# The second routed stage by regions, its routing done beside the state space

## The chip, the cores and the metric

The kernel runs on one core of a Trainium2 chip. The metric is the time of one execution on the device, in microseconds (us). The engines are TensorE (PE; its weight loads are listed as PEld), VectorE (DVE), ScalarE (ACT), GpSimd (POOL) and SyncE (SP, which here only issues DMAs).

## The reference, cut to what matters

Four layers follow each other on a float32 array x of 4 batches x 512 tokens x 128 features. Each layer adds its result to x:

```
x = x + attention(layernorm(x))            # 16 heads, causal
x = x + routed_top1(layernorm(x))          # each token goes to 1 of 8 experts
x = x + state_space(layernorm(x))          # 256 inner channels, 16 states, scan over 512 tokens
x = x + routed_top2(layernorm(x))          # each token goes to 2 of 8 experts, weighted by softmax

routed: logits = xn @ router.T;  expert(s) = the largest one (two)
        y = (silu(xn @ gate[e].T) * (xn @ up[e].T)) @ down[e].T      # 352 hidden columns
```

In the state space, each channel and each of the 16 states n runs h = exp(delta*A_n)*h + (delta*x)*B_n over the tokens, and y is the sum over n of C_n*h, plus a skip, projected back to 128 features. Each batch starts from a zero state.

## The kernel before, in words

`program` calls four stages: `attention`, `routed_ffn` with tag f0 (top 1), `state_space`, and `routed_ffn` with tag f1 (top 2). Each stage is a block of five instruction streams, one per engine, written out by hand and joined by semaphores. A block ends when all engines have ended. Tokens lie as 16 groups of 128 (TT = 4 groups per batch).

**routed_ffn** has a head, a tile loop and a tail. Head: each batch is normalised (DVE L793, with its statistics from L98, L101, L109), stored to the DRAM array `tokens` (SP L764), transposed (PE L1012) and multiplied by the router (PE L1021). DVE then picks the experts with a row of small instructions (L803 to L815). Matmuls with bf16 one-hots (L1032, L1035) count how many tokens before each one go to the same expert. From this, the place of every token in a list sorted by expert is worked out (L828 to L837). More one-hot matmuls (L1044) turn that list round, so that it says for each of 23 (f0) or 39 (f1) tiles of 128 rows which tokens it holds. Tile loop: for tile s, POOL gathers 128 rows (`tile_in`, L986, an indirect DMA from `tokens`). PE transposes them (L1052), ACT copies the result (L946), and PE multiplies by gate and up (`gate_up`, L1063). ACT does silu (L952), DVE the product (`hidden`, L897), PE the down projection (L1072), and ACT copies it out (L958). POOL then scatters the 128 rows to the DRAM array `pair_y` (L1000, an indirect DMA). DVE copies the expert's weights into a ring of four ahead of this (`weights`, L890, after it has read the expert's number into a register). The ring of gathered tiles has four slots. Step s of PE is gate_up(s+1), the transpose of s+2, down(s). Tail: `pair_y` is loaded back (SP L774), weighted (ACT L977, DVE L917) and added to x (DVE L923).

**state_space** runs 64 steps i = 16b + n, for batch b and state n. ACT makes the decay (L1450; for i it waits for the scan of i-2), POOL the inflow (L1332; up to 4 ahead), DVE the scan (L1295). PE multiplies the state by the output weights into `z` (L1519). For 9 of 16 steps DVE adds C_n*z to x (L1284, two steps later), and for the others (`BY_ACT`) ACT scales (L1420) and PE sums in `acc` (L1539). DVE adds `acc` to x at n = 1 of the next batch (`residual`, L1250). Beside the steps of batch b, the inputs of batch b+1 are prepared on fixed steps. PE's jobs are in `PE_SIDE` (the number indexes `PREPARE`), ACT's and DVE's in `side`. All these PE jobs use one PSUM bank, `misc`, one after another: `ready_bank` waits until the last user has been emptied. ACT's `b_out` (L1359) copies the rows B_n; SP stores them to DRAM and loads each one back broadcast to 128 partitions (L1204, L1208). So POOL's first inflow of a batch waits for `b_out`, a store and a load. POOL normalises batches 2 and 3 at n = 10 (L1215).

## Time and profile before

| | us |
|---|---|
| median of 3 runs (lowest, highest) | 761.63 (760.00, 763.03) |
| the profiled execution | 761.93 |
| its span, first to last instruction | 760.1 |

| engine | busy, us | share of the span |
|---|---|---|
| PE | 590.9 | 78% |
| PEld | 448.2 | 59% |
| DVE | 503.6 | 66% |
| ACT | 377.4 | 50% |
| POOL | 354.9 | 47% |

In the span, attention ends at about 248 us, the first routed stage at 354, the state space at 594, and the second routed stage at 760. All times in the rows below are counted from the start of the span. A share of the whole span is a mean over these four stages, which have different limits, so it does not say what bounds any of them.

### The profile page before, as it was taken

What the parts mean: (1) busy time and instruction counts of PE and PEld (TensorE: products, weight loads), DVE (VectorE), ACT (ScalarE), POOL (GpSimd) and SP (SyncE); (2) the same over time, 40 slices, a digit from 0 to 9 for tenths busy, and PEclk for the clock granted to TensorE, in tenths of its full rate; (3) what the DMA queues carried; (4) which work ended last, traced back from release to release, by engine and by line L of the source; (5) the groups of instructions that cost most, each with busy time, mean ns of one, the idle gap of its engine ahead of it and who ended that gap; (6) DMA issues with size and microseconds to landing.
All of it is one profiled execution on the core that took longest, in us unless ns stands there. A gap on an engine that the chain in (4) does not pass through costs nothing. (4 is left out here: it accounts for less than half of the span.)

```text
span 760.1 us, 12878 instructions
## 1 busy us (share of the span) xinstructions
PE 590.9 (78%) x4469; PEld 448.2 (59%) x4469; DVE 503.6 (66%) x966; ACT 377.4 (50%) x770; POOL 354.9 (47%) x250
## 2 busy tenths in 40 slices
PE   2288999999997539882879989989978636888880
PEld 0145555556554538771367777777867536877770
DVE  7477778687650665444279889889899585544433
ACT  2124665756564214331769768777756303333332
POOL 6204032040000027773098788777784005777771
PEclk9998999999999559996989999999999657999996
DMA  2704013041000531122132231231330350111115
GB/s 89 198 9 165 3 61 110 3 138 33 3 2 1 184 139 39 45 48 67 57 107 61 81 101 42 89 95 42 113 101 12 99 206 29 49 48 45 46 45 177
DMA packets 43876, 56.63 MB, mean 74 GB/s; under 512 B 5104, under 2 KB 31024, under 8 KB 43824
## 3 DMA queue, kind: packets, MB, share of 16 engines
q1 hardware_dynamic: 38976, 46.57, 19.3%
q0 software_dynamic: 4608, 9.19, 4.5%
q8 instruction: 30, 0.49, 0.3%
q14 instruction: 22, 0.18, 0.1%
q10 hardware_dynamic: 240, 0.20, 0.1%
HBM read 35.81 MB, written 7.34 MB: 57 GB/s over the span
## 5 line engine op out<-in xcount | busy, mean ns | idle before, releaser
L1332 POOL TENSOR_TENSOR m_inflow<-m_dx,m_b_all 128x1024 f32<-128x1024 f32 x64 | 152.1, 2402 | 55.6 <-DVE m_state L1295 21.8
L1295 DVE TENSOR_TENSOR_SCAN m_state<-m_decay,m_inflow 128x1024 f32<-128x1024 f32 x64 | 145.3, 2284 | 18.2 <-POOL m_inflow L1332 7.7
L986 POOL DMA_INDIRECT f_xs<-f_tokens,f_token x62 | 66.5, 1072 | 178.5 <-DVE f_token L867 160.3
L1519 PEld LDWEIGHTS m_z<-pack_later_f,m_state 128*128 128x128 f32 x1024 | 125.4, 195 | 39.0 <-issue 25.1
L1519 PE MATMUL m_z<-pack_later_f,m_state 128*128 128x128 f32 x1024 | 128.2, 279 | 11.8 <-DVE x_sb L1284 6.5
L350 DVE TENSOR_REDUCE a_row_max<-a_mx 128x2 f32<-128x256 f32 (+3 forms) x128 | 102.4, 820 | 47.7 <-PE a_mx L635 47.3
L491 ACT ACTIVATE a_probs<-a_st 128x512 f32<-128x512 f32 x160 | 92.0, 596 | 70.6 <-PE a_st L607 68.4
L1450 ACT ACTIVATE m_decay<-m_rate,m_a_neg 128x511 f32<-128x511 f32 x128 | 83.5, 693 | 21.5 <-DVE m_state L1295 21.2
L1000 POOL DMA_INDIRECT f_pair_y<-f_y,f_pair x62 | 69.4, 1119 | 29.8 <-ACT f_y L958 17.3
L633 PE MATMUL a_mx<-a_KA,a_QA 96*128 96x128 bf16 (+3 forms) x256 | 67.5, 317 | 16.9 <-DMA a_QA<-a_parts 12.8
L897 DVE TENSOR_TENSOR f_hid<-f_sg,f_p_u 128x384 f32<-128x384 f32 x62 | 34.4, 554 | 69.5 <-PE f_p_u L1063 69.5
L605 PE MATMUL a_st<-a_QA,a_KA 99*128 99x512 bf16 (+3 forms) x256 | 67.4, 309 | 6.9 <-ACT a_probs L491 6.7
L890 DVE COPY f_w_now<-f_w_all 128x1152 f32 x62 | 47.9, 773 | 23.6 <-issue 17.1
L234 POOL TENSOR_TENSOR a_rest<-a_feat,a_parts 128x512 f32<-128x512 f32 x12 | 14.4, 1200 | 88.7 <-DVE a_parts L340 88.7
L1063 PE MATMUL f_p_g<-f_xsT,f_w_now 128*128 128x128 f32 x372 | 54.9, 286 | 0.0
L635 PE MATMUL a_mx<-pack_first_bf 128*128 128x128 bf16 x256 | 53.8, 229 | 0.0
L1063 PE MATMUL f_p_u<-f_xsT,f_w_now 128*128 128x128 f32 x372 | 53.4, 282 | 0.0
L1072 PE MATMUL f_p_y<-f_w_now,f_hid 128*128 128x128 f32 x372 | 52.6, 277 | 0.9 <-ACT f_y L958 0.9
L946 ACT COPY f_xsT<-f_p_turn 128x128 f32<-128x128 f32 x62 | 16.5, 266 | 72.3 <-PE f_p_turn L1052 72.3
L1063 PEld LDWEIGHTS f_p_g<-f_xsT,f_w_now 128*128 128x128 f32 x372 | 48.4, 198 | 0.6
L607 PE MATMUL a_st<-pack_first_bf 128*128 128x128 bf16 x256 | 48.7, 224 | 0.0
L1063 PEld LDWEIGHTS f_p_u<-f_xsT,f_w_now 128*128 128x128 f32 x372 | 48.5, 199 | 0.0
(208 smaller groups left out, 963.7 us busy)
## 6 DMA issues: line engine op xcount, KB each, us to landing
m_b_all<-m_b_kept SPq DMA_DIRECT2D x64, 256.0 KB, 3.3
f_w_all<-in_f_w SPq DMA_DIRECT2D x16, 576.0 KB, 7.9
a_QA<-a_parts SPq DMA_DIRECT2D x44, 128.0 KB
a_KA<-a_parts SPq DMA_DIRECT2D x44, 128.0 KB
f_back<-f_pair_y SPq DMA_DIRECT2D x12, 256.0 KB, 4.1
f_tokens<-f_xn SPq DMA_DIRECT2D x8, 256.0 KB, 2.3
x_sb<-in_x SPq DMA_DIRECT2D x4, 256.0 KB, 4.2
out<-x_sb SPq DMA_DIRECT2D x4, 256.0 KB, 2.4
```

The lines of the kernel that those rows point to most:

```text
L350: nc.vector.reduce_max(row_max[:, q % 2, r, 2 * p:2 * p + 2], mx[:, m % 2, :, 0:P * (r + 1)], AX_X).then_inc(mx_read, 1)
L491: nc.scalar.activation(dst, src, ACT.Exp).then_inc(exp_done, 1)
L605: mm(out, KA[0:ROWS + 3, b % 2, h, j * P:(j + 1) * P], QA[0:ROWS + 3, b % 2, h, j * P:S], start=True, stop=False)
L633: mm(mx[:, m % 2, a, 0:P * (r + 1)], QA[0:ROWS, b % 2, h, tiles[r]], KA[0:ROWS, b % 2, h, 0:P * (r + 1)], start=True, stop=False)
L635: last = mm(mx[:, m % 2, a, tiles[r]], ident_b[:], mask_q[:], start=False, stop=True)
L986: nc.gpsimd.indirect_dma_start(xs[:, s % RING, :], None, tokens, bass.IndirectOffsetOnAxis(ap=token[:, s:s + 1], axis=0)).then_inc(xs_in[s ...
L1000: nc.gpsimd.indirect_dma_start(pair_y, bass.IndirectOffsetOnAxis(ap=pair[:, s:s + 1], axis=0), y[:, s % RING, :], None).then_inc(y_out[s % ...
L1063: last = mm(to[:, k, c:c + P], w_now[:, r, w0 + c:w0 + c + P], xsT[:, k, :], start=True, stop=True)
L1295: nc.vector.tensor_tensor_scan(state[:, i % 3, :, :].rearrange("p h t -> p (h t)"), decay[:, i % 2, :, :].rearrange("p h t -> p (h t)"), i ...
L1332: nc.gpsimd.tensor_tensor(inflow[:, k, :, :], dx[:, b % 2, :, :], b_all[:, k, :] .rearrange("p (o t) -> p o t", o=1) .broadcast_to([P, HAL ...
L1450: last = nc.scalar.activation(decay[:, i % 2, half, 1:], rate[:, b % 2, half, 1:], ACT.Exp, scale=a_neg[:, half, n:n + 1])
L1519: last = mm(z[:, i % 2, t * P:(t + 1) * P], state[:, i % 3, half, t * P:(t + 1) * P], w_out[:, half, :], start=(half == 0), stop=(half == ...
```

## The change

The second routed stage no longer gathers. A class `Regions` gives each expert a region of CAP = 2048 rows in a DRAM array `sorted_x`. A row is now 132 floats: 128 features, the pair's number (where its result goes in `pair_y`) and three of padding. Each token's two rows are *scattered* to their place in the region of their expert as soon as their batch is routed; tiles are then plain loads of 128 consecutive rows.

- In the first routed stage, POOL fills the constants ahead of its gathers and SP issues nine DMAs that fill all of `sorted_x` with padding rows, behind the weight loads and ahead of the loads of `pair_y`.
- In `state_space`, batch r (0, 1, 2) is normalised, turned, routed and scattered during batch r+1, on the steps of `ROUTES` (the second number of each pair is for r = 2). Batch 3 is done behind the last step. The scatters, 8 per batch, are one per step on n = 5 to 12 for r = 0 and 1, together behind step 63 for r = 2, and at the end for r = 3. PE's jobs for it take their turns in `misc`. `conv`, `b`, `c` and their ACT jobs move one step later (the first `conv` piece from n = 7 to 8).
- The expert weights of the second stage are loaded by SP on every other step of batch 1.
- DVE normalises batches 2 and 3 for the state space at n = 13 (before: POOL, n = 10).
- `region_tiles` takes the place of the second `routed_ffn`: only the list of tiles is worked out, then the tile loop. There SP loads a tile at a row read from `origin`, and POOL copies the 128 numbers of a tile (`numbers_of`) and issues one scatter per tile. PE, ACT and DVE do in a step what they did before.

In the diff below, a method whose body is left out has its content in a comment. DVE's list of tiles in `region_tiles` is a chain of eleven instructions that ends with `origin`; seven more give the tiles' experts and the pairs' weights.

```diff
-def routed_ffn(nc, x_sb, A, C, tag, top_k, out=None):
+class Regions:
+    def __init__(self, nc, ctx, tag, top_k, C):
...
+        self.NS = (self.KT * P + E * (P - 1)) // P          # 39
+        self.SPARE = E + self.NS - self.KT                  # 15
...
+    def constants(self, pool):
+        nc.gpsimd.memset(self.pad[:], 0.0).then_inc(self.consts_ready, 1)       # [P, 15, 132]
...
+        nc.gpsimd.memset(self.rows[:], 0.0).then_inc(self.consts_ready, 1)      # [P, 2, 2, 4, 132]
...
+    def fill(self, sp):
+        sp.wait_ge(self.consts_ready, 2)
+        for e in range(E):
+            sp.dma_start(self.sorted_x[e * CAP:(e + 1) * CAP, :].rearrange("(k p) d -> p k d", p=P),
+                         self.pad[:, e:e + 1, :].broadcast_to([P, CAP // P, ROW])).then_inc(self.pad_out, 16)
+        sp.dma_start(self.sorted_x[E * CAP:, :]...
...
+    def stats_of(self, dve, b, x_sb, link):       # 4 bn_stats, 4 bn_aggr
+    def std_of(self, act, b):
+        act.wait_ge(self.consts_ready, self.CONSTS)
+        self.nc.scalar.activation(self.table[:], self.eps[:], ACT.Sqrt)
+        act.wait_ge(self.mv_ready, TT * (b + 1))
+        self.nc.scalar.activation(self.std[:], self.mv[:, :, 1], ACT.Sqrt, bias=self.eps[:]).then_inc(self.std_ready, 1)
+    def normalise(self, dve, b, x_sb, link):      # reciprocal, 4 tensor_scalar 128x128, 2 small for the numbers
+    def again(self, act, b):                      # ACT copies the 4 rows for the second choice, 128x512
+    def turn(self, pe, b, out):                   # 4 transposes
+    def turned(self, act, b, bank):               # ACT copies 128x512
+    def logits_of(self, pe, b, out):              # 4 matmuls, 8 columns each
+    def choose(self, dve, b, bank, link):         # 14 instructions on 128x32, 13 of them in a chain
+    def ranks_of(self, pe, b, out):               # 9 bf16 matmuls
+        pe.wait_ge(self.hot_ready, self.top_k * (b + 1))
...
+    def place(self, dve, b, bank, link):          # 5 instructions on up to 128x64
+    def scatter(self, pool, b, v):
...
+        self.nc.gpsimd.indirect_dma_start(self.sorted_x, bass.IndirectOffsetOnAxis(ap=self.pos[:, b, v:v + 1], axis=0),
+                                          self.rows[:, b % 2, k, t, :], None).then_inc(self.rows_out[b % 2], 16)

@@ routed_ffn, SP and POOL
+            R.fill(sp)
...
+            R.constants(pool)

@@ region_tiles (new)
+            sp.wait_ge(origin_ready, 1)
+            for done in R.rows_out:
+                sp.wait_ge(done, 16 * KT // 2)
+            for s in range(NS):
+                row = sp.value_load(origin[0:1, s:s + 1], min_val=0, max_val=E * CAP + (NS - KT - 1) * P)
+                if s >= RING:
+                    sp.wait_ge(xs_psum, s - RING + 1)
+                    sp.wait_ge(pair_ready, s - RING + 1)
+                sp.dma_start(xs[:, s % RING, :], R.sorted_x[bass.ds(row, P), :]).then_inc(xs_in[s % RING], 16)
...
+            link(nc.vector.tensor_tensor_scan(ends[:], tiles[:], tiles[:], 0.0, ALU.add, ALU.bypass))
+            link(nc.vector.tensor_scalar(jump[:], tiles[:], -float(P), float(CAP), ALU.mult, ALU.add))
...
+            nc.vector.tensor_copy(origin[:], origin_f[:]).then_inc(origin_ready, 1)
...
+            for s in range(RING - 1):
+                numbers_of(s)
+            for s in range(NS):
+                if s + RING - 1 < NS:
+                    numbers_of(s + RING - 1)        # waits for the tile; tensor_copy 128x1
+                pool.wait_ge(pair_ready, s + 1)
+                pool.wait_ge(y_ready, s + 1)
+                nc.gpsimd.indirect_dma_start(R.pair_y, ...

@@ state_space
-        PE_SIDE = {0: [0], 1: [1], 2: [2], 3: [3], 4: [4], 5: [5], 6: [6], 7: [7], 9: [8], 11: [9], 12: [10]}
+        PE_SIDE = {0: [0], 1: [1], 2: [2], 3: [3], 4: [4], 5: [5], 6: [6], 8: [7], 10: [8], 12: [9], 13: [10]}
+        ROUTES = {"stats": (2, 2), "std": (4, 5), "normalise": (5, 5), "turn": (7, 6), "turned": (9, 8), "again": (10, 9),
+                  "logits": (14, 7), "choose": (15, 8), "ranks": (15, 8), "place": (16, 10)}
+        SCATTERS = ([DS + 5 + v for v in range(R.KB)], [DS - 1] * R.KB)
...
+                if DS <= i and i % 2 == 0 and (i - DS) // 2 < E:
+                    R.weights(sp, A, (i - DS) // 2)
...
+                if n == 13 and b + 2 < B:                     # DVE
+                    normalise(nc.vector, b + 2)
...
-                if n == 10 and b + 2 < B:                     # POOL
-                    pool.wait_ge(rstd_all, 1)
-                    normalise(nc.gpsimd, b + 2)
...
+                for r in range(B - 1):
+                    for v, at in enumerate(SCATTERS[r == B - 2]):
+                        if i == DS * (r + 1) + at:
+                            R.scatter(pool, r, v)
+            for v in range(R.KB):
+                R.scatter(pool, B - 1, v)
...
-                    6: [(sizes, 1)], 8: [(softs,)], 10: [(convolved, 0)], 12: [(convolved, 1)], 13: [(b_out,)],
-                    14: [(c_out,)]}
+                    6: [(sizes, 1)], 8: [(softs,)], 11: [(convolved, 0)], 13: [(convolved, 1)], 14: [(b_out,)],
+                    15: [(c_out,)]}

@@ program
-        routed_ffn(nc, x_sb, A, C, "f0", 1)
-        state_space(nc, x_sb, C)
-        routed_ffn(nc, x_sb, A, C, "f1", 2, out)
+        R = Regions(nc, ctx, "f1", 2, C)
+        routed_ffn(nc, x_sb, A, C, "f0", 1, R)
+        state_space(nc, x_sb, A, C, R)
+        region_tiles(nc, x_sb, R, out)
```

## Rows read from the trace of the kernel before

**Rows 1.** Busy time by stretch: us, busy per engine (instructions), PEclk, DMA share, GB/s
```profile
372.00:592.00 220.00, 200.14 (x1281) 157.75 (x1279) 189.79 (x221) 155.50 (x298) 165.22 (x75) 0.98 0.26 78
...
593.50:634.60 41.10, 17.51 (x115) 15.61 (x115) 30.02 (x112) 7.93 (x14) 3.06 (x4) 0.54 0.40 144
...
634.60:742.00 107.40, 90.90 (x734) 85.22 (x735) 50.70 (x77) 40.67 (x116) 80.29 (x73) 0.99 0.16 46
...
427.00:482.00 55.00, 52.59 (x330) 40.76 (x329) 48.05 (x56) 41.45 (x79) 43.70 (x21) 0.97 0.24 78
...
262.00:276.00 14.00, 3.63 (x40) 3.25 (x40) 9.59 (x33) 0.60 (x1) 0.00 (x0) 0.50 0.70 286
```

**Rows 2.** Timeline (start us, us, engine, line, what), state space's end, last stage's start
```profile
592.88 0.69 DVE L1250 TENSOR_TENSOR x_sb<-m_acc,x_sb 128x512 f32<-128x512 f32 x1
...
594.37 0.29 DVE L98 BATCH_NORM_STATS2 f_stats<-x_sb 128x6 f32<-128x128 f32 x1
...
596.65 1.11 DVE L793 TENSOR_SCALAR f_xn<-x_sb,f_mv,f_rstd 128x128 f32<-128x128 f32 x4
...
619.10 0.18 DVE L839 TENSOR_SCALAR f_low_i<-f_pos 128x32 int32<-128x32 int32 x1
...
619.31 0.18 DVE L840 CAST f_low<-f_low_i 128x32 f32<-128x32 int32 x1
...
634.88 1.49 PE L1063 MATMUL f_p_g<-f_xsT,f_w_now 128*128 128x128 f32 x6
```

**Rows 3.** Timeline of the tile loop: PE, its last tile, and POOL beside DVE
```profile
641.63 0.83 PE L1063 MATMUL f_p_g<-f_xsT,f_w_now 128*128 128x128 f32 x6
...
643.75 0.83 PE L1063 MATMUL f_p_g<-f_xsT,f_w_now 128*128 128x128 f32 x6
...
681.97 1.38 POOL L1000 DMA_INDIRECT f_pair_y<-f_y,f_pair  x1 [0.30 <-issue]
...
685.33 0.99 POOL L1000 DMA_INDIRECT f_pair_y<-f_y,f_pair  x1 [0.30 <-issue]
...
681.74 0.76 DVE L890 COPY f_w_now<-f_w_all 128x1152 f32 x1 [0.30 <-issue]
...
742.97 0.27 ACT L958 COPY f_y<-f_p_y 128x128 f32<-128x128 f32 x1 [1.09 <-PE f_p_y L1072]
```

**Rows 4.** POOL's instructions by form: count, busy us, mean ns, idle before
```profile
L1000 POOL DMA_INDIRECT f_pair_y<-f_y,f_pair x62 | 69.4, 1119 | 29.8 <-ACT f_y L958 17.3 <-issue 12.5
...
L986 POOL DMA_INDIRECT f_xs<-f_tokens,f_token x62 | 66.5, 1072 | 178.5 <-DVE f_token L867 160.3 <-issue 17.1 <-PE f_p_turn L1052 1.2
...
L1323 POOL TENSOR_SCALAR m_taps<-pack_first_f,pack_later_f 128x128 f32<-128x128 f32 x8 | 4.7, 594 | 8.3 <-POOLq L672 8.3
...
L1632 POOL MEMSET const-float32-1.0<- 128x1 f32 x1 | 0.1, 98 | 0.0
```

**Rows 5.** One tile, f_xs: DMA from issue to landing
```profile
DMA to landing us min/median/max: 2.4/2.7/3.8
```

**Rows 6.** Waits of DVE in batch 1 (427 to 482): us, times, longest
```profile
DVE m_state L1295 <- POOL m_inflow L1332: 2.5, 1, 2.5
...
DVE m_state L1295 <- ACT m_decay L1450: 2.4, 2, 1.3
...
DVE m_xi L1236 <- issue: 1.6, 2, 1.0
```

**Rows 7.** Timeline, ACT's side job and the scan that waits (n = 4, 5)
```profile
449.47 1.28 ACT L1450 ACT_TABLE_LOAD   x1
...
452.15 2.29 DVE L1295 TENSOR_TENSOR_SCAN m_state<-m_decay,m_inflow 128x1024 f32<-128x1024 f32 x1 [2.47 <-POOL m_inflow L1332]
```

**Rows 8.** Timeline, ACT's decay, POOL's inflows and DVE's scans 15 and 16
```profile
426.16 1.28 ACT L1450 ACTIVATE m_decay<-m_rate,m_a_neg 128x511 f32<-128x511 f32 x2
...
430.08 21.10 POOL L1332 TENSOR_TENSOR m_inflow<-m_dx,m_b_all 128x1024 f32<-128x1024 f32 x9 [4.50 <-DMA m_b_all<-m_b_kept]
...
430.84 4.54 DVE L1295 TENSOR_TENSOR_SCAN m_state<-m_decay,m_inflow 128x1024 f32<-128x1024 f32 x2 [1.03 <-ACT m_decay L1450]
```

More of the change, by code:

```diff
@@ L1155, in state_space, with routing @@
                    ("conv", 0), ("conv", 1), ("b", 0), ("c", 0)]
-        PE_SIDE = {0: [0], 1: [1], 2: [2], 3: [3], 4: [4], 5: [5], 6: [6], 7: [7], 9: [8], 11: [9], 12: [10]}
+        PE_SIDE = {0: [0], 1: [1], 2: [2], 3: [3], 4: [4], 5: [5], 6: [6], 8: [7], 10: [8], 12: [9], 13: [10]}
+        ROUTES = {"stats": (2, 2), "std": (4, 5), "normalise": (5, 5), "turn": (7, 6), "turned": (9, 8), "again": (10, 9),
+                  "logits": (14, 7), "choose": (15, 8), "ranks": (15, 8), "place": (16, 10)}
+        PE_ROUTE, LATE = ("turn", "logits", "ranks"), ("ranks",)
+        SCATTERS = ([DS + 5 + v for v in range(R.KB)], [DS - 1] * R.KB)
+        def routing(i, jobs):
+            return [(job, r) for r in range(B - 1) for job in jobs
+                    if i == DS * (r + 1) + ROUTES[job][r == B - 2]]
         banks = [misc] + [decay[:, k, half, :] for k in range(2) for half in range(HALVES)]
@@ L1163, in state_space @@
                 uses += [(*PREPARE[k], b + 1) for k in PE_SIDE.get(n, ())]
+            uses += [(job, 0, r) for job, r in routing(i, PE_ROUTE)]
+        uses += [("turn", 0, B - 1), ("logits", 0, B - 1), ("ranks", 0, B - 1)]
         def by_act(i):
@@ L1193, in emptied @@
                     "x": (xi_ready, HALVES * b + half + 1), "b": (b_copied, b + 1), "c": (c_ready, b + 1),
-                    "delta": (size_ready, HALVES * b + half + 1), "conv": (xc_ready, HALVES * b + half + 1)}[job]
+                    "delta": (size_ready, HALVES * b + half + 1), "conv": (xc_ready, HALVES * b + half + 1),
+                    "turn": (R.xnT_ready, b + 1), "logits": (R.logits_read, b + 1), "ranks": (R.placed, b + 1)}[job]
         block = ctx.enter_context(nc.Block())
@@ L1220, in _ @@
         def _(dve):
+            link = Chain(dve, R.route)
             nc.vector.memset(xi[:, :, 0:DC - 1], 0.0).then_inc(consts_ready, 1)
@@ L1273, in _, with route @@
             side = {6: [(gated, 0)], 7: [(gated, 1)], 10: [(rates,)]}
+            def route(job, b):
+                if job == "stats":
+                    dve.wait_ge(x_done, b + 1)
+                    R.stats_of(dve, b, x_sb, link)
+                elif job == "normalise":
+                    R.normalise(dve, b, x_sb, link)
+                elif job == "choose":
+                    full("logits", 0, b)
+                    R.choose(dve, b, bank("logits", 0, b), link)
+                else:
+                    full("ranks", 0, b)
+                    R.place(dve, b, bank("ranks", 0, b), link)
             def add(i):
@@ L1301, in _ @@
                         job(b + 1, *args)
+                for job, r in routing(i, ("place",)):
+                    route(job, r)
                 if i >= DVE_LAG and (i - DVE_LAG) % DS in BY_DVE:
@@ L1305, in _ @@
                     residual(b - 1)
+                for job, r in routing(i, ("stats", "normalise", "choose")):
+                    route(job, r)
+                if n == 13 and b + 2 < B:
+                    normalise(nc.vector, b + 2)
             for i in range(N_STEPS - DVE_LAG, N_STEPS):
@@ L1309, in _ @@
             residual(B - 1)
+            for job in ("stats", "normalise", "choose", "place"):
+                route(job, B - 1)
         @block.gpsimd
@@ L1455, in _ @@
                         job(b + 1, *args)
+                for job, r in routing(i, ("std", "turned", "again")):
+                    route(job, r)
                 if i >= ACT_LAG and (i - ACT_LAG) % DS in BY_ACT:
@@ L1460, in _ @@
                     scale(i)
+            for job in ("std", "turned", "again"):
+                route(job, B - 1)
         @block.tensor
@@ L1508, in _, with route @@
                 convolve(half, 0, 0, DC)
+            def route(job, b):
+                out = ready_bank(job, 0, b)
+                {"turn": R.turn, "logits": R.logits_of, "ranks": R.ranks_of}[job](pe, b, out).then_inc(misc_full, 1)
             def outputs_of(i):
@@ L1562, in _ @@
                     gather(i)
+            for job in PE_ROUTE:
+                route(job, B - 1)
 def program(nc, A, out):
```

350 lines of the change are left out of this document (340 added, 10 removed).

## The prediction, made before the changed kernel was run

> **What bounds the kernel now.** I read the busy time by stretch first, then the timeline where one stretch ends and the next begins, then the waits inside the two stretches that the change touches. The table by stretch [rows 1] shows the state space at 220 us, the last stage's head at 41.1 and its tile loop at 107.4. In the head DVE is busy for 30.0 of 41.1 us: a chain of small instructions. In the loop PE is busy for 90.9 of 107.4 us, but it isn't the bound. Each tile costs POOL a gather and a scatter, 1.07 + 1.12 us, and a gap of 0.30 behind each [rows 3, 4]. That is 2.79 us a tile, and 39 tiles of it are 109 us, the loop's length. Where gathered tiles lie ready, PE starts one tile every 2.12 us (641.63 to 643.75) [rows 3]. In the state space two engines are nearly full: in the 55 us of batch 1 PE is busy for 52.6 and DVE for 48.1 [rows 1]. DVE's few waits there are 2.5 us at one scan, 2.4 at two others, and 1.6 before the gated products [rows 6].
>
> **Part 1, the last stage's head (less).** Before, the last addition of the state space ends at 593.57 (592.88 + 0.69) and the first gate matmul starts at 634.88: 41.3 us [rows 2]. After, this stretch holds, for batch 3 alone:
> - statistics 1.2, square root 0.4, reciprocal 0.2 and the four subtractions 1.2 (596.65 took 1.11) [rows 2]: 3.0 with the gaps;
> - transposes 1.1, ACT's copy 0.6 (a decay, two passes over 511 columns, took 1.28 [rows 8]), logits 1.3: 3.0;
> - `choose`: 14 instructions on 32 elements. Such a one takes 0.18 and the next starts 0.21 later (619.10 to 619.31) [rows 2]: 3.0;
> - the nine count matmuls 0.8 (0.07 each, and a latency), `place` 1.1: 1.9;
> - eight scatters at 1.10 + 0.30 [rows 3, 4]: 11.2, and 0.4 for the end of the block. The next block's first work waits for them, since a block ends when POOL has ended. (At the end of the state space, 0.4 passed before DVE went on, and 0.8 to the first statistics at 594.37 [rows 2].)
> - the chain to `origin`, 11 instructions of 0.2 to 0.45: 3.5;
> - SP's register read and the load, 0.7 + 2.7, the gathers' median landing [rows 5], then transpose and copy 0.7: 4.1. DVE's way through the experts to the first weights (0.9 + 1.2 + 1.8 us) ends at about the same time, which I bound at 1 us later.
> The sum is 30.1. The gap behind the last scatter isn't waited for, so 29.8. The saving is 11.5 us (bounds 8 to 14: the link between two small instructions could be worth twice its 0.03 to 0.04, and the scatters could go at 0.99).
>
> **Part 2, the tile loop (less).** From the first gate matmul to the last copy (634.88 to 742.97) it takes 108.1 us [rows 2, 3]. After, POOL has one scatter (1.12 + 0.30) and one copy of 128x1 with its gap. The trace has no such copy. A memset of 128x1 takes 0.10 and an operation on 128x128 takes 0.59 [rows 4]; I take 0.10 + 0.30, nearest in size. POOL then needs 1.8 us, less than PE's 2.12. SP's loads need no POOL. A tile's load may start three steps ahead (6.4 us) and lands in 2.4 to 3.8 [rows 5]. So PE sets the pace: the first tile 5.7 us (PE is at half clock after the idle head, as in the 1.49 us of six matmuls at 634.88 against 0.83 at 641.63 [rows 2, 3]), 38 more at 2.15, less 1.6 for the last ones, which have no gate_up: 86 us. The saving is 22 us. The other bound has the longest kind of scatter, 1.45, the large copy and two gaps: 2.64 us a tile, a saving of only 3.5. The tail behind the last copy stays as it is.
>
> In the trace a scatter that started beside DVE's weight copy (681.74, 0.76 us) took 1.38, and one alone 0.99 [rows 3]. This I have in the mean of 1.12. The Trainium skill (SBUF — State Buffer, Who interferes with whom) has a rule that speaks against the change: a GpSimd instruction is blocked completely by a VectorE copy in its two-port mode until that one ends. With every scatter blocked by a whole copy the period would be 0.99 + 0.76 + 0.70 = 2.45 us, and the saving would be 10.6 us. The trace shows 0.39 lost where 0.53 of the copy was still to run, so it agrees in direction. This is one way into the second rival.
>
> **Part 3, the state space (more).** DVE receives, per batch routed inside (three of them), statistics 1.2, reciprocal, four subtractions and numbers 1.5, `choose` 2.9, `place` 1.05: 6.65 us. Batches 2 and 3 of the state space's own norm come on top, 1.1 each. What hides them is read from DVE's waits:
> - The wait of 2.5 at n = 5 is put down to POOL, but POOL's nine inflows from 430.08 on (i = 16 to 24) run to 451.2, so i = 21 was long ready. The scan starts at 452.15, and ACT's decay ended just before: a table load ends at 450.75 and the decay takes 1.3 [rows 6, 7, 8]. It is the second table load in that step. The change adds a third table load, a small activation and the root there: 1.8 us on the path. This hides the statistics.
> - The 1.6 before the gated products hides 1.1 of the 1.5 [rows 6].
> - The norm at n = 13 is hidden by the wait of 1.3 for ACT before scan 14 [rows 6]. If it isn't, it costs 2.2 in all.
> - `choose` at n = 15 has 0.4 of waits to hide in.
> - `b_out` moves one ACT step later: a decay 1.3, a scale 1.0, the conv copy 0.7 and a wait on PE, 3.5 us. POOL's first inflow of the batch already waits 4.5 us for its rows [rows 8]; it ends at 432.4 (430.08 + 2.34) and the scan that needs it, the second of the two at 430.84, starts at 433.1. So 3.5 us come onto the path at the boundary into batch 1. At the next two, `choose` hides all but 0.6.
> For r = 0 and 1: 2 x (1.8 + 0.4 + 2.5 + 1.05 + 0.6) = 12.7. For r = 2 nothing hides it, because the last batch has no side work that DVE waits for: 6.65. With the boundary's 3.5 it is 22.9 us.
> The scatters cost POOL 1.4 per step on eight steps (3.7 with the inflow's 2.34 against the 3.4 of a mean step). Its lead of two to three steps shrinks by at most 5 us and covers this. If the lead is gone, it costs up to 5 a batch. The scatters of r = 2 lie behind the last inflow, beside DVE's last work. ACT's two copies (1.2) fall where it waits for PE. PE gets 2.1 us a batch, and `ranks` waits for `choose` (1.1) with the next z behind it. The eight weight loads are on the queue of the b_all loads, which have three steps of slack. Nothing for these. Bounds for the whole part: 12 (waits absorb 10 more) and 34 (PE's one-bank handshakes pass each delay on).
>
> **Part 4, the first routed stage (more).** The fill moves (16384 + 896) x 528 bytes = 9.1 MB. At the 286 GB/s of the weight loads [rows 1] it is 32 us beside some eleven tiles, ahead of the loads of `pair_y` at 348. A gather may take 4.3 us before the loop feels it (two rounds of POOL, less PE's 1.6); its longest was 3.8 [rows 5]. I take 2 us. Bounds: 0, and 12 if rows of 528 bytes go at half the rate and delay the loads. POOL's constants lie in its idle head.
>
> **Sum.** It is made against the profiled execution: 761.93, of which 760.1 is the span. 760.1 - 11.5 - 22.0 + 22.9 + 2.0 = 751.5, and with the 1.8 around the span 753.3. That execution stands 0.3 above the median of the runs, so I say 753.
>
> **The rivals.**
> - *More is hidden in the state space.* DVE's and PE's additions fall into each other's waits, as batch 1 has 7 us of DVE idle. Against it: they stand on fixed steps, most where DVE runs without a gap. Part 3 costs 13: 743.
> - *POOL stays the bound of the tile loop (the other side).* For it: blocked scatters, an unseen small copy and its semaphores. Against it: the mean scatter in a loop with a copy in each tile is 1.12. At 2.55 us a tile the loop is 15 longer: 768. From 2.38 a tile the whole is slower than before.
> - *The state space stretches beyond its terms.* `turn` waits for the gated product, `ranks` for `choose`, both in PE's order and in one bank, with PE at 52.6 of 55. Part 3 costs 32: 762.
> - *The fill costs 12 in the first routed stage*: 763 to 765.
>
> **How the numbers follow.** Forecast 0.50 (its own range 746 to 760), then 0.15, 0.15, 0.12, 0.08. A measurement can tell about 0.5% from no change, so faster is under 757.8 and slower over 765.4. Faster: 0.42 of the forecast, all of the first rival, and a little of the third: 0.58. Same: 0.20. Slower: 0.22. The range, 739 to 769, leaves out the ends of the first and second rivals.
>
> **What would show it.** The first gate matmul of the last stage comes 29 to 30 us behind the last addition; gate matmuls of neighbouring tiles 2.1 to 2.2 us apart, POOL with idle time before its scatters; scans from first to last 23 us longer, with a larger wait at n = 5 and one at the first boundary; gathers of the first stage landing in 3 us. The forecast is wrong if the loop's period is over 2.3, or the state space grows by under 16 or over 29 us.

## The result and the profile after

The changed kernel takes 792.23 us (median of 4 runs, 789.71 to 795.94), against 761.21 for the kernel before on the same chip (4 runs). The ratio is 1.041, with a 95% interval of 1.036 to 1.046. The forecast was 753.0 with a range of 739 to 769. It was wrong in sign and missed by 39 us; the time lies outside the range. Of all executions behind the medians of this document one, of the variant of experiment 9 with `xn` at step 5, fell in a slow state (1037.9 us at a granted clock of 0.567, its neighbours at 0.90 to 0.92) and is left out.

| stretch | before, us | after, us | moved | forecast |
|---|---|---|---|---|
| to the first scan of the state space | 380.8 | 389.9 | +9.1 | +2.0 |
| first scan to the last addition (start) | 212.1 | 264.5 | +52.4 | +22.9 |
| last addition (end) to the first gate matmul | 41.3 | 32.8 | -8.5 | -11.5 |
| first gate matmul to the last copy of y (start) | 108.1 | 86.3 | -21.8 | -22.0 |
| the span | 760.1 | 792.1 | +32.0 | -8.6 |

The saving in the last stage came nearly as worked out: 30.3 us against 33.5. The loss is in the two stages that were to pay for it, 61.5 us against 24.9. What is left, 0.8 us, lies behind the last copy.

The first fence is the busy time by stretch, with the columns of [rows 1]. Its first line is the state space of the kernel before, cut at the same marks; the other three are the state space, the head and the tile loop of the changed kernel.

```profile
380.80:592.88 212.08, 195.62 (x1266) 155.75 (x1266) 188.53 (x221) 150.35 (x291) 162.82 (x74) 0.98 0.25 76
...
389.90:654.40 264.50, 218.00 (x1329) 170.86 (x1329) 235.80 (x330) 162.14 (x309) 181.55 (x90) 0.92 0.27 85
...
655.10:687.90 32.80, 4.11 (x23) 3.32 (x24) 12.33 (x54) 3.17 (x6) 8.27 (x10) 0.53 0.07 21
687.90:774.90 87.00, 85.80 (x740) 84.99 (x739) 49.75 (x76) 40.94 (x117) 45.91 (x75) 0.98 0.21 57
```

In the tile loop PE is now busy for 85.8 of 87.0 us and POOL for 45.9, where before POOL was busy for 80.3 and set the pace. In the state space DVE is busy for 235.8 of 264.5 us (the third busy column). Before, the same stretch had 188.5 us of DVE in 212.1. So 47 of the 52 us are DVE's own busy time, and 5 are waits. PE's granted clock is lower there too (0.92 against 0.98) and PE is busy for 218.0 us instead of 195.6, but what a slower PE costs here can only lie in DVE's waits, which grew by 5. DVE has 109 instructions more than the 221 of before, most of them on 32 to 64 elements. At the 0.2 us that such a one took in the head before, they would be some 22 us.

The timeline of DVE in the changed kernel at the boundary between batches 1 and 2 (start us, us, engine, line, what) shows where the other half comes from:

```profile
500.37 2.29 DVE L1761 TENSOR_TENSOR_SCAN m_state<-m_decay,m_inflow 128x1024 f32<-128x1024 f32 x1 [0.78 <-ACT m_decay L1937]
504.68 0.19 DVE L787 COPY f1r_logits<-m_misc 128x32 f32<-128x32 f32 x1 [2.02 <-PE m_misc L780]
505.03 0.19 DVE L792 TENSOR_REDUCE f1r_top<-f1r_logits 128x4 f32<-128x32 f32 x1 [0.16 <-DVE f1r_logits L787]
505.25 0.19 DVE L793 TENSOR_TENSOR f1r_score<-f1r_logits,f1r_top 128x32 f32<-128x32 f32 x1
505.48 2.23 DVE L794 TENSOR_TENSOR f1r_score<-f1r_score,pack_later_f 128x32 f32<-128x32 f32 x1
507.75 0.19 DVE L796 TENSOR_REDUCE f1r_best<-f1r_score 128x4 f32<-128x32 f32 x1
507.97 2.05 DVE L797 TENSOR_TENSOR f1r_onehot<-f1r_score,f1r_best 128x32 f32<-128x32 f32 x1
510.05 2.25 DVE L798 CAST f1r_onehot_b<-f1r_onehot 128x32 bf16<-128x32 f32 x1
512.22 0.18 DVE L800 SCALAR_TENSOR_TENSOR f1r_logits<-f1r_onehot,f1r_logits 128x32 f32<-128x32 f32 x1
...
512.88 0.19 DVE L794 TENSOR_TENSOR f1r_score<-f1r_score,pack_later_f 128x32 f32<-128x32 f32 x1
...
513.66 2.29 DVE L1761 TENSOR_TENSOR_SCAN m_state<-m_decay,m_inflow 128x1024 f32<-128x1024 f32 x1
...
516.61 1.94 DVE L825 CAST f1r_pos<-f1r_pos_f 128x8 uint32<-128x8 f32 x1
```

And POOL in the same stretch:

```profile
502.95 9.32 POOL L1806 TENSOR_TENSOR m_inflow<-m_dx,m_b_all 128x1024 f32<-128x1024 f32 x4 [6.15 <-DVE m_state L1761]
516.09 2.43 POOL L1806 TENSOR_TENSOR m_inflow<-m_dx,m_b_all 128x1024 f32<-128x1024 f32 x1 [3.83 <-DVE m_state L1761]
```

L794 multiplies 32 elements. It takes 2.23 us at 505.48, and 0.19 at 512.88. POOL makes four inflows from 502.95 to 512.27, 2.33 each on average, and then waits. The three slow instructions end at 507.71, 510.02 and 512.30: within 0.1 us of the ends of POOL's second, third and fourth inflow (507.61, 509.94, 512.27). From 512.3 on, with POOL still, all take 0.18 to 0.19. The cast of eight numbers at 516.61 ends at 518.55 and POOL's next inflow at 518.52. `choose` takes 9.0 us instead of 3.0, and the scan behind it waits.

Not all forms are hit. Here is the changed kernel's state space by form (count, busy us, mean ns, idle before):

```profile
L753 DVE TENSOR_SCALAR f1r_rows<-x_sb,f1r_mv,f1r_rstd 128x128 f32<-128x128 f32 x12 | 7.3, 669 | 0.1
L1668 DVE TENSOR_SCALAR m_xn<-x_sb,m_mv,m_rstd 128x128 f32<-128x128 f32 x8 | 5.5, 748 | 0.0
L798 DVE CAST f1r_onehot_b<-f1r_onehot 128x32 bf16<-128x32 f32 x6 | 5.4, 904 | 0.2
L794 DVE TENSOR_TENSOR f1r_score<-f1r_score,pack_later_f 128x32 f32<-128x32 f32 x6 | 5.3, 879 | 0.2
L797 DVE TENSOR_TENSOR f1r_onehot<-f1r_score,f1r_best 128x32 f32<-128x32 f32 x6 | 4.9, 810 | 0.2
L793 DVE TENSOR_TENSOR f1r_score<-f1r_logits,f1r_top 128x32 f32<-128x32 f32 x6 | 4.1, 682 | 0.2
L825 DVE CAST f1r_pos<-f1r_pos_f 128x8 uint32<-128x8 f32 x3 | 4.1, 1359 | 0.1
...
L823 DVE TENSOR_TENSOR f1r_place<-f1r_place,f1r_onehot 128x64 f32<-128x64 f32 x3 | 2.9, 961 | 0.1
...
L796 DVE TENSOR_REDUCE f1r_best<-f1r_score 128x4 f32<-128x32 f32 x6 | 1.1, 186 | 0.2
...
L821 DVE TENSOR_TENSOR f1r_place<-m_misc,f1r_base 128x64 f32<-128x64 f32 x3 | 0.6, 200 | 0.0
```

The long ones read two tiles of SBUF, or are copies, casts and operations with a scalar from SBUF to SBUF. The reductions (L796, 186 ns) and what has one input in PSUM (L821 reads the bank `misc`, 200 ns) keep their time. The six groups of `choose` and `place` that are hit (L793, L794, L797, L798, L823, L825) have 26.7 us of busy time. At 0.18 each (0.22 for L823) it would be 5.5, so 21.2 us are blocking. The Trainium skill (SBUF — State Buffer, Who interferes with whom) has it so: a DVE instruction with two inputs in SBUF contends with a GpSimd instruction that reads SBUF, one in a two-port mode contends with GpSimd too, and reductions never do; whichever of the two was issued first blocks the other completely. The trace agrees: two SBUF inputs (L794, L797, L823) and copies, casts and scalar operations (L798, L825, L753) are held, reductions are not. Which mode the latter ran in it does not show.

### The profile page after: what moved, and what is told of

The parts are those of the page before. It is cut to its first block and busy times, and to the rows that moved or that the text cites. A ratio compares the mean times of both kernels' runs of the same rounds, so it can differ in the third digit from the quotient of the medians.

```text
span 792.1 us, 13284 instructions
## 1 busy us (share of the span) xinstructions
PE 593.4 (75%) x4439; PEld 451.3 (57%) x4439; DVE 533.9 (67%) x1019; ACT 384.3 (49%) x780; POOL 348.3 (44%) x281
## 3 DMA queue, kind: packets, MB, share of 16 engines
q1 hardware_dynamic: 59904, 57.28, 24.9%
## 5 line engine op out<-in xcount | busy, mean ns | idle before, releaser
L2015 PE MATMUL m_z<-pack_later_f,m_state 128*128 128x128 f32 x1024 | 137.4, 291 | 20.9 <-DVE x_sb L1750 13.4
L1937 ACT ACTIVATE m_decay<-m_rate,m_a_neg 128x511 f32<-128x511 f32 x128 | 83.3, 690 | 60.5 <-DVE m_state L1761 60.3
L1482 POOL DMA_INDIRECT f1r_pair_y<-f_y,f_pair x39 | 39.8, 1020 | 39.4 <-ACT f_y L1445 39.0
L635 PEld LDWEIGHTS a_mx<-a_KA,a_QA 96*128 96x128 bf16 x256 | 26.0, 102 | 36.9 <-DMA a_QA<-a_parts 13.2
L1750 DVE SCALAR_TENSOR_TENSOR x_sb<-m_z,m_c_cols,x_sb 128x128 f32<-128x128 f32 x144 | 39.8, 339 | 6.3 <-PE m_z L2015 6.3
L607 PEld LDWEIGHTS a_st<-a_QA,a_KA 99*128 99x128 bf16 x256 | 25.2, 99 | 30.9 <-issue 13.8
L837 POOL DMA_INDIRECT f1r_sorted_x<-f1r_rows,f1r_pos x32 | 31.7, 989 | 24.0 <-DVE f1r_pos L825 17.0
L1161 POOL DMA_INDIRECT f_xs<-f_tokens,f_token x23 | 25.2, 1094 | 35.1 <-DVE f_token L1042 25.0
L1388 DVE COPY f_w_now<-f1r_w_all 128x1152 f32 x39 | 29.6, 760 | 15.0 <-PE f_p_y L1513 13.7
L580 PE MATMUL a_pv<-a_probs,a_V 128*32 128x256 f32 (+3 forms) x512 | 37.8, 436 | 0.7 <-ACT a_probs L493 0.7
L1395 DVE TENSOR_TENSOR f_hid<-f_sg,f_p_u 128x384 f32<-128x384 f32 x39 | 21.6, 555 | 20.8 <-PE f_p_u L1504 20.6
```

Source lines behind the costliest of these rows:

```text
L607: mm(out, KA[0:ROWS + 3, b % 2, h, j * P:(j + 1) * P], QA[0:ROWS + 3, b % 2, h, j * P:S], start=True, stop=False)
L635: mm(mx[:, m % 2, a, 0:P * (r + 1)], QA[0:ROWS, b % 2, h, tiles[r]], KA[0:ROWS, b % 2, h, 0:P * (r + 1)], start=True, stop=False)
L1482: nc.gpsimd.indirect_dma_start(R.pair_y, bass.IndirectOffsetOnAxis(ap=pair[:, s:s + 1], axis=0), y[:, s % RING, :], None).then_inc(y_out[s ...
L1937: last = nc.scalar.activation(decay[:, i % 2, half, 1:], rate[:, b % 2, half, 1:], ACT.Exp, scale=a_neg[:, half, n:n + 1])
L2015: last = mm(z[:, i % 2, t * P:(t + 1) * P], state[:, i % 3, half, t * P:(t + 1) * P], w_out[:, half, :], start=(half == 0), stop=(half == ...
```

## The experiments

Ratios are to the kernel before, timed beside them on the same chip, with the 95% interval. The kernel before had a median of 763.18 us beside the first four, 762.65 beside the next four and 762.03 beside the last four. The theory from here on (theory A in the expectations): DVE's small instructions in `choose` and `place` are blocked by POOL's inflows; fill and block end account for the rest. The rival (B): what costs is their number, the handshakes and the fuller PE.

**1. The blocked operands moved to PSUM.** All that `choose` and `place` hold between two instructions goes to free columns of the bank that the logits and counts lie in. The instructions and their order stay; only the signal that the logits have been read comes two instructions later.

```diff
-  link(nc.vector.tensor_tensor(score[:], logits[:], across(top), ALU.is_equal))
+  score = bank[:, 384:384 + TT * E].rearrange("p (t e) -> p t e", e=E)
+  link(nc.vector.tensor_tensor(score, logits, across(top), ALU.is_equal))
   ... the same for onehot, second (the logits of k = 1) and pos_f
```

> The changed kernel with the operands of choose and place in PSUM: scores, one-hots, second logits and the summed places stand in free columns of the misc bank, so each of these VectorE instructions has at most one SBUF input and none is an SBUF to SBUF copy. Same instructions, same count, same steps. Theory A: no such instruction takes over 0.3 us, the 21 us that they took beyond 0.2 each go, and the time falls by 15 to 21 us, to 771 to 777. Rival B (the state space grew by the handshakes of the misc bank and by choose waiting for PE): the time stays at 792 within 2.

Measured: 767.44 us, 1.0075 [1.0049, 1.0102]: 25 us less than the changed kernel, and 4 more than theory A had as its best. In its profile the first scan to the last addition takes 240.5 us instead of 264.5. By form:

```profile
L805 DVE TENSOR_TENSOR m_misc<-m_misc,pack_later_f 128x32 f32<-128x32 f32 x8 | 1.6, 200 | 0.8 <-DVE m_misc L802 0.6
L808 DVE TENSOR_TENSOR m_misc<-m_misc,f1r_best 128x32 f32<-128x32 f32 x8 | 1.6, 199 | 0.3
...
L809 DVE CAST f1r_onehot_b<-m_misc 128x32 bf16<-128x32 f32 x8 | 1.5, 191 | 0.3
...
L837 DVE CAST f1r_pos<-m_misc 128x8 uint32<-128x8 f32 x4 | 0.7, 166 | 0.1
```

None is blocked. POOL is as busy as in the changed kernel beside them (181.4 us, 181.6 there): in that boundary it makes six inflows in a row where it had made four.

```profile
498.05 13.94 POOL L1818 TENSOR_TENSOR m_inflow<-m_dx,m_b_all 128x1024 f32<-128x1024 f32 x6 [6.11 <-DVE m_state L1773]
```

So it is where the operands lie, not how many instructions there are. The state space as a whole fits: DVE is busy for 215.3 us instead of 235.8, which is 20.5 of the 24; the rest is a shorter wait, with PE's granted clock at 0.96 instead of 0.92.

```profile
384.90:625.40 240.50, 210.33 (x1329) 165.17 (x1329) 215.32 (x331) 161.98 (x309) 181.42 (x90) 0.96 0.30 93
```

The rival is out for these 24 us. The state space still takes 28.4 more than before.

**2. POOL held instead.** POOL's first inflow of batches 2 and 3 waits until `choose` is done; the operands stay in SBUF.

```diff
+  if n == 0 and b >= 2:
+      pool.wait_ge(R.hot_ready, 2 * (b - 1))
   nc.gpsimd.tensor_tensor(inflow ...
```

> The changed kernel with one wait more: GpSimd does not start the first inflow of batches 2 and 3 before choose of that boundary is done. Theory A: with GpSimd idle the instructions of choose for r = 0 and 1 take 0.19 each, which gives back 6.1 us twice; the inflow comes 2.4 us later on the path, twice; so the time falls by about 7, to 785. Rival B: the instructions stay slow, and the wait is added: 797.

Measured: 784.75 us, 1.0295 [1.0247, 1.0343]: 7.5 less. An added wait made the kernel faster, which the rival excluded. The profile shows why it gives less than the first experiment:

```profile
L825 DVE CAST f1r_pos<-f1r_pos_f 128x8 uint32<-128x8 f32 x3 | 5.9, 1955 | 0.1
...
L823 DVE TENSOR_TENSOR f1r_place<-f1r_place,f1r_onehot 128x64 f32<-128x64 f32 x3 | 4.6, 1550 | 0.1
...
L798 DVE CAST f1r_onehot_b<-f1r_onehot 128x32 bf16<-128x32 f32 x6 | 1.3, 213 | 0.2
```

The cast of `choose` fell from 904 to 213 ns. The instructions of `place`, which come one scan later, now meet POOL making up its lead: from 961 and 1359 ns to 1550 and 1955.

**3. The disputed price alone.** In the kernel before, with nothing of the change, 16 multiplications of 128x32 stand ahead of the scan at n = 8 of each batch. One kernel reads both inputs from SBUF, the other takes one from PSUM.

```diff
+  if n == 8:
+      for j in range(16):
+          nc.vector.tensor_tensor(small[:, j, :], w_skip[:, 0, 0:32], OTHER, ALU.mult)
   # OTHER: w_skip[:, 1, 0:32], or decay[:, i % 2, 0, 0:32] (PSUM)
```

> The kernel before with one addition: ahead of the scan of step n = 8 of each of the four batches, DVE multiplies two 128x32 pieces of SBUF into a third, 16 times, with no wait between them. It costs the disputed instructions by themselves, with nothing else of the change. Theory A (a small DVE instruction with both inputs and its output in SBUF does not end while a POOL inflow of 2.34 us runs): DVE is held until POOL has used up its lead of two to three inflows, so each group costs 16 x 0.1 to 0.2 = 1.6 to 3 us and 4 to 7 us more, in all 20 to 40: 781 to 801. Single ones show durations of up to 2.3 us. Rival B (the price is the instruction's own 0.18 and nothing else): 16 x 0.1 to 0.2 x 4 = 6 to 12: 768 to 774.

> The same 64 multiplications at the same place in the kernel before, but the second input is read from PSUM (the decay's bank that the scan behind them reads). Theory A: one input in SBUF leaves POOL and DVE to run side by side, so they cost their own time, 0.1 to 0.2 each, 6 to 12 us in all: 768 to 774, and no duration over 0.4 us. Rival B: the same time as with both inputs in SBUF, whatever that is.

Measured: 771.07 us (1.0103 [1.0064, 1.0141]) with both in SBUF and 764.86 us (1.0030 [1.0007, 1.0053]) with one in PSUM. The two differ by 6.2 us, with intervals that don't overlap, and the sign is as in theory A; the rival's equal times are out. The sizes aren't as expected: theory A had 781 to 801 for the first, which landed where the rival had it (768 to 774), and 768 to 774 for the second, which cost less. In batch 1 the timelines of the kernel with both in SBUF show why. DVE:

```profile
410.13 4.06 DVE L1297 TENSOR_TENSOR m_small<-m_w_skip 128x32 f32<-128x32 f32 x16
```

POOL beside it:

```profile
407.98 3.60 POOL L1216 TENSOR_SCALAR m_xn<-x_sb,m_mv,m_rstd 128x128 f32<-128x128 f32 x4
411.55 2.38 POOL L1335 TENSOR_TENSOR m_inflow<-m_dx,m_b_all 128x1024 f32<-128x1024 f32 x1
416.53 2.35 POOL L1335 TENSOR_TENSOR m_inflow<-m_dx,m_b_all 128x1024 f32<-128x1024 f32 x1 [2.60 <-DVE m_state L1298]
```

The group was held once, by the inflow that ended at 413.93, and took 4.06 us; with one input in PSUM it took 1.64. The four groups took 4.06, 3.21, 2.22 and 3.28, against 1.64 each: 6.2 us in all, which is the whole difference of the two runs. In each of the four POOL had only one inflow left before it had to wait for the scan itself, and that alone keeps a group to one hold. These 16 also don't wait for each other, while in `choose` most wait for the one before, which could leave POOL room to start the next inflow in between; that this matters is not shown, as no run separates the two. In `choose` the hold cost up to one inflow per held instruction, for as many inflows as POOL had to make. Such a chain does worst at a batch boundary, where POOL had waited and had four to make.

**4. POOL normalises batches 2 and 3 again.** At n = 10, as before the change; all else is the changed kernel.

> The changed kernel with one part undone: GpSimd normalises batches 2 and 3 at n = 10 again. Theory A (the shared interface): a VectorE instruction with two inputs in SBUF, or a copy or tensor_scalar from SBUF to SBUF, cannot run while GpSimd runs an inflow. The two norms took 2.3 and 3.2 us in the changed kernel instead of 1.1, and all 5.5 us lie on VectorE's path, so the time falls by 3 to 5.5 us, to about 788. Rival, the prediction's view: the norm at n = 13 lies in a wait for ScalarE, so the time stays at 792 within 1.

Measured: 790.22 us, 1.0355 [1.0322, 1.0387], 2.0 less than the changed kernel, with intervals that overlap, so by itself it settles nothing; 788 and 792 were expected. The two groups of four on DVE took 2.32 and 3.19 us in the changed kernel, against 1.11 for the same form in [rows 2].

**5. The fill spread over the state space.** 17 pieces on steps 0 to 16; the expert weights go to steps 20 to 34.

```diff
-  R.fill(sp)                       # nine DMAs, first routed stage
+  if i < 2 * E + 1:
+      R.fill(sp, i)                # one piece per step of the state space
```

> The changed kernel with the fill moved: 17 pieces, one on each of steps 0 to 16 of the state space behind that step's b_all load, and the weights of the last stage on steps 20 to 34. If the fill is what delays the first routed stage, its gathers land in 2.4 to 3.8 us again and the stage is 8 to 9 us shorter; the b_all loads have three steps of slack against 2.8 us of transfers per step, so the state space stays; the time falls by 7 to 9, to about 784. Rival: the transfers are only moved, and GpSimd waits for b_all instead: 790 or more.

Measured: 783.65 us, 1.0272 [1.0230, 1.0315]: 8.6 less. The first scan comes at 382.4, before it was 380.8 and in the changed kernel 389.9. From there to the last addition it takes 262.6, no more than the 264.5 of the changed kernel, so beside the state space the fill costs nothing that shows. What it did in the first routed stage stands in the DMA view of the changed kernel (262 to 354 us; KB each, median us to landing; the first row has the DMAs' busy tenths in 40 slices):

```profile
DMA  9999999999999999999941111122111122222300
...
f1r_sorted_x<-f1r_pad SPq DMA_DIRECT2D x8, 1056.0 KB, 14.1
...
f_xs<-f_tokens,f_token POOLq DMA_INDIRECT x23, 3.5
```

and in its timeline of POOL:

```profile
280.94 1.50 POOL L1161 DMA_INDIRECT f_xs<-f_tokens,f_token  x1 [0.30 <-issue]
286.12 0.95 POOL L1161 DMA_INDIRECT f_xs<-f_tokens,f_token  x1 [3.67 <-issue]
292.98 1.43 POOL L1175 DMA_INDIRECT f_pair_y<-f_y,f_pair  x1 [5.91 <-ACT f_y L1133]
```

The DMA engines are at nine tenths or more for half of the stage. The first gather is issued at 276.80 and its tile is turned at 284.51. A gather lands in 2.5 to 7.7 us (median 3.5) against 2.4 to 3.8 [rows 5], and PE's transposes wait 21.0 us for their tiles in this stage (before: 14.0).

**6. Batch 3's scatters in the last block.** Not at the end of the state space's block, but ahead of POOL's tile loop.

> The changed kernel with one edit: the eight scatters of batch 3 are issued by POOL in the last block, ahead of its tile loop, and not at the end of the state space's block. Theory: in the changed kernel 3.0 us pass between the end of the last scatter and the next block's first work, and the 11 instructions for origin and the first three weights stand behind that. Moved, they lie beside the scatters (9.9 us), which then alone set the head, with the last scatter's landing in parallel to the block's start. From the last addition to the first gate matmul 32.8 us become about 25, and the time goes from 792 to 784. Rival: the small DVE instructions for origin are blocked one by one by the scatters (0.97 of every 1.27 us), so that 11 of them take up to 11 us beside the scatters; the head then ends after scatters 9.9 + landing 2.7 + load 3.4 anyway and still gains 4 to 6: 787.

Measured: 789.0 us, 1.0333 [1.0292, 1.0373], 3.2 less; 8 and 5 were expected. The interval overlaps with that of the changed kernel, so the gain rests on the profile: the head takes 28.9 us instead of 32.8. The rival's mechanism is wrong as well: DVE's chain for `origin` ran beside the scatters with hardly a hold (0.17 to 0.48 us each, as with no scatter beside them, and 0.34 for one of 0.17). What sets the head now is this part of the timeline:

```profile
678.47 0.97 POOL L837 DMA_INDIRECT f1r_sorted_x<-f1r_rows,f1r_pos  x1 [0.30 <-issue]
681.85 10.74 SPq L1334 DMA_DIRECT2D f_xs<-f1r_sorted_x  x8
683.74 0.18 PEld L1495 LDWEIGHTS f_p_turn<-pack_first_f,f_xs 128*128 128x128 f32 x1 [17.12 <-DMA f_xs<-f1r_sorted_x]
```

The last scatter is issued by 679.44, has landed by 681.85, and the first tile is there at 683.74. That is a row of scatters, a landing and a load, all on the path. Two scatters beside the weight copy took 1.25 and 1.18 instead of 0.97.

**7. The three repairs together.** Operands in PSUM, fill spread, scatters late.

> The changed kernel with three edits at once: operands of choose and place in free columns of the misc bank, the fill spread over steps 0 to 16 of the state space with the weights on steps 20 to 34, and batch 3's scatters in the last block. If each gives what it gives alone (792.2 to 767.4 by the first, 8.6 by the second, 5 to 8 by the third), the time is 767.4 - 8.6 - 6.5 = 752, range 748 to 756: faster than the kernel before (763) by 1 to 2%. Rival: the fill's DMAs delay the b_all loads once DVE runs faster there, or the parts overlap: 758 to 760.

Measured: 758.64 us, 0.9949 [0.9930, 0.9969]: outside the range of 748 to 756, at the rival's number, and yet faster than the kernel before. By its profile (span 755.0) the scan begins at 380.4, the state space takes 241.5, the head 28.5, the tile loop 86.3. Against [rows 1 to 3] and the span of before that is +29.4 - 12.8 - 21.8 = -5.2. The delay of the b_all loads that the rival named doesn't show: the state space took 240.5 with the operands in PSUM alone. The sum of medians was too large, by the profiles because the run with the operands in PSUM had lost only 4 us to its fill (first scan at 384.9), not 9. The fill's price in that stage isn't a constant.

**8. The b projection early.** In PE's order `b` goes from step 12 to 7, `turn` and the conv pieces one step later each; ACT copies b out at n = 8 instead of 14.

```diff
-  PE_SIDE = {..., 6: [6], 8: [7], 10: [8], 12: [9], 13: [10]}
+  PE_SIDE = {..., 6: [6], 7: [9], 9: [7], 11: [8], 13: [10]}
```

> The changed kernel with another order of PE's side jobs in a batch: the b projection on step 7 (it was on 12), turn on 8 (7), the two conv pieces on 9 and 11 (8 and 10); ACT copies b out on step 8 (14) and the conv results on 12 and 14 (11 and 13). It tests the boundary term of the sum (3.5 us at the first boundary, where the first inflow of a batch waits for the rows B). Theory: the store and the load of the rows then lie beside inflows, POOL's first inflow of a batch waits only for the conv result and dx, and the first addition of acc, 62.1 us behind the first scan, comes 3 to 4 us earlier (58 to 59 us as in the kernel before); at the other two boundaries choose hides most of it. Time 792 to 788. Rival: conv one step later delays dx by the same step, and nothing moves: 792.

Measured: 786.05 us, 1.0318 [1.0281, 1.0356]: 6.2 less, where 0 to 4 were expected. The gain isn't where it was expected. The first addition of `acc` comes 60.3 us behind the first scan (before 58.5, changed 62.1), so the first boundary gave 1.8. Most of the rest goes with fewer holds. The six groups of `choose` and `place` have 21.9 us instead of 26.7, and DVE's `xn` 2.2 instead of 5.5: 8.1 us together, where the state space as a whole became 7.6 shorter. (The first scan came 2.4 us earlier as well in this profile, at 387.5; the edit doesn't touch what lies ahead of it, so this is the varying price of the fill.) The first two `choose` chains were now held twice each and not three times; why fewer instructions met an inflow I did not follow up.

**9. All four, and two variants.** First all four edits; then DVE's `xn` moved to step 5 behind the routing's rows; then, in its place, POOL's `xn` at n = 10.

> The kernel with the operands of choose and place in PSUM, the spread fill and the late scatters of batch 3 (758.6), with the early b projection as well. With the blocked instructions gone choose no longer covers the other two boundaries, so the gain should be 4 at the first and 0 to 2 at each of the others: 753, range 750 to 756. Rival: no gain, 758.6.

> The same with DVE's normalisation of batches 2 and 3 moved from step 13 to step 5, directly behind the routing's normalisation, so that both wait for one POOL inflow at most and not for two. It should save 0.7 to 2 us on each of two batches: 1.5 to 4 below the run without it. Rival: the scan at n = 6 then comes later and PE, which is full there, pays it: no difference or 2 us slower.

> The same as the run with all four edits (753 expected), with batches 2 and 3 normalised by POOL on step 10, as in the kernel before. By itself this edit was worth 2.0 us (790.2 against 792.2): 2 below. Rival: POOL, which now has the scatters, runs out of lead on steps 10 to 12 (four of 0.6 to 0.9 us), and it costs what it saves: no difference.

Measured: 755.43 us (0.9909 [0.9875, 0.9942]) for all four, 759.51 us (0.9959 [0.9929, 0.9989]) with `xn` at step 5, 760.72 us (0.9973 [0.9947, 1.0000]) with POOL's `xn`. The first has the lowest median of all and is faster than both kernels, at the upper end of what was expected (750 to 756); its interval just overlaps with that of the three repairs, so the gain of the fourth edit is not clear of noise by the times. The two variants bring no gain, where 1.5 to 4 and 2 were expected. With all four edits `xn` isn't held at step 13 any more (0.33 us each, as in the kernel with the early b projection), so there was nothing to save. In their profiles the state space takes 241.0 and 240.9 us instead of 238.1. That the variant with step 5 is slower is not shown, as its interval overlaps with that of the first; POOL's `xn`, which looked worth 2 us in the changed kernel, is 5 slower here by the medians, 3 of them in the state space.

## Why the prediction was wrong

**What bounds the kernel before, and the tile loop.** Right. POOL's pair of DMAs was the bound; without the gather PE sets 2.12 us a tile, and the loop takes 86.3 us (86 forecast). This is the end of the loop in the changed kernel, ACT's copies of y:

```profile
764.46 0.27 ACT L1445 COPY f_y<-f_p_y 128x128 f32<-128x128 f32 x1 [0.40 <-PE f_p_y L1513]
...
766.58 0.27 ACT L1445 COPY f_y<-f_p_y 128x128 f32<-128x128 f32 x1 [0.40 <-PE f_p_y L1513]
```

The copy of the numbers took 0.19 to 0.20 where I had bounded it with the 0.10 and the 0.59 of [rows 4], and the scatter 1.02 on average. That POOL stays the bound fell with this.

**The head.** 32.8 against 29.8, a saving of 8.5 where the bounds were 8 to 14. The scatters took 9.9, not 10.9 (11.2 less the last gap): nothing ran beside them. From the finished rows to the start of `choose` it took 0.7 more than the 3.0 put for it, and 0.8 passed between the last position and the first scatter, for which nothing was put. The largest miss is the block's end. I took it as 0.4 from the end of the state space before, where POOL had no DMA under way. It was 3.0:

```profile
676.30 0.97 POOL L837 DMA_INDIRECT f1r_sorted_x<-f1r_rows,f1r_pos  x1 [0.30 <-issue]
680.19 1.28 ACT L1427 ACT_TABLE_LOAD   x1 [19.71 <-PEq L1537]
680.23 0.17 DVE L1354 TENSOR_TENSOR f_count<-f1r_base,f1r_first 128x8 f32<-128x8 f32 x1 [13.54 <-PEq L1537]
```

That is near the time a scatter needs to land (2.4 in experiment 6, where the block ends 0.54 us behind DVE's last work). So the block seems to end only when POOL's DMAs have landed; experiment 6 removed the term with the scatters and fits this, but does not show what is waited for.

**The state space: the step that failed.** It grew by 52 us, where the prediction called itself wrong from 29 on. I priced the small instructions of `choose` and `place` at 0.21 us from [rows 2], a head in which POOL is idle, and moved that price to a place where POOL adds for 2.34 us at a time. I had weighed blocking for the tile loop's scatters alone. The term "choose 2.5, place 1.05" per batch was low by 21 us over the three batches by the durations, and experiment 1 gave 24. The same step failed in two more terms. The rows of the routing, four at 277 ns in [rows 2], took 669 on average: 4.7 us in twelve. The norm of batches 2 and 3, which I held hidden by a wait of 1.3, took 5.5 us of DVE. With the 22.9 of the forecast these make 54, and 52.4 were measured.

The other terms of this part:
- The boundary into batch 1, 3.5 us: right. Scan 16 started 5.9 us behind scan 15, against 2.3 before, with this wait:

```profile
446.29 4.62 DVE L1761 TENSOR_TENSOR_SCAN m_state<-m_decay,m_inflow 128x1024 f32<-128x1024 f32 x2 [3.62 <-POOL m_inflow L1806]
```

- ACT's third table load, 1.8 in each of two batches: too much. From the scan of n = 2 to that of n = 5 it takes 11.4 us in batch 1 (12.2 before) and 13.6 in batch 2 (12.5 before), 0.3 in all and not 3.6. ACT's load seems to have fitted beside DVE's statistics. The waits hid more than I had read from them.
- `choose` at n = 15 waits 2.0 us for PE's logits, in two batches (the line of 504.68 above), for which I had nothing. The last two about cancel.

The rival that the state space stretches by 32 had the right place and the wrong way: handshakes with PE, of which DVE's waits show 4 us. What stretched it is none of the rivals that I named.

**The fill.** 9.1 us in this profile, within the bounds of 0 and 12 and near the rival's 12, not the 2 that I took. The term that failed is the slack of a gather: I had the longest gather of before (3.8) stand for one under a full DMA load, where the longest was 7.7. It varies: by the first scan the stage lost between 4 and 10 us in the runs that kept the fill there.

**The chances.** "Slower" had 0.22, and the bound for the state space of 34 us. Both rested on prices from stretches in which the other engine was still. An estimate in hindsight, with the blocking weighed for this stage as for the tile loop: one inflow per two-input instruction or cast, as far as POOL has inflows to make, which is three in a `choose` and one in a `place`. That is some 9 us for each `choose` and 3 for each `place`, where 2.9 and 1.05 were put; the last `choose` meets fewer. The state space then comes to 22.9 + 20 to 25, and the forecast to 775.

## What to carry to other kernels

When small VectorE instructions move beside a GpSimd stream, price them by their form and by what GpSimd does at that place, not by their duration elsewhere: with two SBUF inputs, or as a copy or cast within SBUF, each can cost up to one whole GpSimd instruction. Keep the operands of such a chain in PSUM, with one SBUF input at most; here this was worth 25 of 792 us with no fewer instructions. A bulk transfer that nobody waits for belongs where the DMA engines have room: the same 9.1 MB cost 4 to 10 us beside gathers, and nothing to be seen beside the scans.

## What the runs showed of the hardware

- An operation with both inputs in SBUF, on 32 elements, took 0.19 us alone and up to 2.27 beside an inflow of some 2.34. One took 2.78: in the last batch of the changed kernel it began in the last third of a scatter and ended with the inflow behind it. On the same elements in PSUM such operations took 0.19 to 0.20 with POOL just as busy.
- Sixteen instructions with both inputs in SBUF and no waits between them, beside a POOL with one inflow left, were held once (4.06 against 1.64 us); in the chain of `choose`, beside four inflows, three of the first seven were held, each by another inflow.
- DVE's two-input instructions ran beside POOL's scatters to DRAM nearly without a hold (0.17 to 0.48 us, experiment 6), unlike beside its additions. The Trainium skill (SBUF — State Buffer, Who interferes with whom) says that two inputs in SBUF contend with a GpSimd instruction that reads SBUF, not with one that only writes it. The trace of experiment 6 agrees, if issuing a scatter is of the second kind; whether the one of 2.78 us above was held by the scatter as well is not settled.
- 0.54 us pass at a block's end when POOL has no scatter under way, 3.0 when it has.
